# Gate product of the last feed-forward as seven block products of 256 columns, added up by VectorE

## The diff under test

The gate product of a task is made of seven products of blocks of 256 (input rows) x 256 (weight rows, token columns), each two 128-row tiles deep: in the code two matmuls of 256 columns each. Four sums of blocks of the gate weights (once for a set) and four of the inputs (once for a group of tokens) are made by GpSimd. The products use the two banks of the gate in turn, one each. ScalarE copies the first out and applies silu to the third; VectorE adds the other five to what is held in SBUF, and one silu on ScalarE over 768 numbers a row follows the last of them. Up gets steps of its own (`GU`), after the gate products; the multiplication with up and the sums of the result move there with it. The wait of a pair value on the copy that frees its buffer is moved from one copy back to two.

```diff
         def g1(task, part):
-                task.gate = self.use("pp", ("act",), 2)
+                task.gate = []
                 task.up = self.use("sc", ("dve",), 2)
-            self.add("G1", task=task, part=part)
+            s = self.add("G1", task=task, part=part)
+            s.gate = []
+            for k in range(2 * part, min(2 * part + 2, 7)):
+                s.gate += self.use("pp", ("act",) if k in (0, 2) else ("dve",), 1)
+            task.gate += s.gate
+
+        def up(task, c):
+
+            self.add("GU", task=task, part=c)
...
             for part in range(3):
                 if following:
                     g1(following, part + 1)
+                if following and part == 2:
+                    up(following, 0)
                 g2(task, part)
+            if following:
+                up(following, 1)
             self.finish_norm()
...
+                if st.kind == "LNT" and st.stage == 4:
+                    b11, b12, b21, b22 = last_blocks(st.group)
+                    t = block_sums(st.group)
+                    pool.wait_ge(by_act["tr"], st.tr[-1].act)
+                    pool.tensor_tensor(t[0], b12, b11, ALU.subtract).then_inc(s_bsum, 1)
...
+                if sums_ahead is not None:
+                    sub = sums_ahead
+                    a11, a12, a21, a22 = by_quarter(dq[sub % 3][:, 0:1024].rearrange("p (c n) -> p c n", c=KC))
+                    t = gate_sums_of(sub)
+                    pool.wait_ge(s_dqd, 3 * sub + 1)
+                    pool.tensor_tensor(t[:, 0], a21, a22, ALU.add).then_inc(s_gwsum, 1)
...
-                if st.kind == "G1" and st.part == 3:
+                if st.kind == "GU" and st.part == 1:
                     task = st.task
                     h = hgate[:, task.n % 2]
...
-                        act.wait_ge(s_pick, n - 1)
+                        act.wait_ge(s_pick, n - 2 if n >= early_pairs + 3 else n - 1)
...
                     act.wait_ge(full["pp"], u.n + 1)
-                    act.activation(silu[:, task.n % 2, st.part // 2, :], bank("pp", u)[:, :],
-                                   ACT.Silu).then_inc(by_act["pp"], 1)
+                    if st.part == 0:
+                        act.activation(gate_held_first[:, r, :], bank("pp", u)[:, 0:256],
+                                       ACT.Copy).then_inc(by_act["pp"], 1)
+                    else:
+                        act.activation(silu_flat[:, r, 0:256], bank("pp", u)[:, 0:256],
+                                       ACT.Silu).then_inc(by_act["pp"], 1)
+                if st.kind == "G1" and st.part == 3:
+                    rest = silu_flat[:, st.task.n % 2, 256:1024]
+                    act.wait_ge(by_dve["pp"], st.gate[0].dve)
+                    act.activation(rest, rest, ACT.Silu).then_inc(s_silu, 1)
...
+                if st.kind == "G1":
+                    task = st.task
+                    first, flat = gate_held_first[:, task.n % 2, :], silu_flat[:, task.n % 2, :]
+                    c22, c21, c12 = flat[:, 768:1024], flat[:, 512:768], flat[:, 256:512]
+                    adds = {1: (first, first), 3: (c22, first), 4: (c22, c22), 5: (c21, first), 6: (c12, first)}
...
+                        dve.wait_ge(full["pp"], u.n + 1)
...
+                        dve.tensor_tensor(dst, other, bank("pp", u)[:, 0:256], ALU.add).then_inc(by_dve["pp"], 1)
+                if st.kind == "GU":
+                    task = st.task
+                    c = st.part
                     if task.n >= 2:
                         dve.wait_ge(full["ou"], gate_tasks[task.n - 2].d[-1].n + 1)
                     dve.wait_ge(full["sc"], task.up[c].n + 1)
-                    dve.wait_ge(by_act["pp"], task.gate[c].act)
+                    dve.wait_ge(by_act["pp"], task.gate[2].act)
+                    dve.wait_ge(s_silu, task.n + 1)
...
-                    ring, u = (("pp", task.gate[c]), ("sc", task.up[c]))[which]
-                    ps = take(ring, u)
+                    for k, u in enumerate(st.gate, 2 * st.part):
+                        a, b = pairs[k]
+                        ps = take("pp", u)
+                        if k in (1, 3):
+                            pe.wait_ge(s_gwsum, 4 * task.sub + (2 if k == 1 else 4))
+                            pe.wait_ge(s_bsum, 4 * task.group + (2 if k == 1 else 4))
+                        fresh = k not in (2, 5, 6)
+                        for c in range(2):
+                            ins = pe.matmul(ps[:, 0:256], a[:, c, :], b[:, c, :, :], start=fresh and c == 0, stop=True,
+                                            skip_group_check=True)
+                        ins.then_inc(full["pp"], 1)
+                if st.kind == "GU":
+                    task = st.task
+                    c = st.part
+                    pe.wait_ge(s_dqd, 3 * task.sub + 2)
+                    w = dq[task.sub % 3][:, 1024:2048].rearrange("p (c n) -> p c n", c=KC)
+                    ps = take("sc", task.up[c])
                     product(ps[:, :], [(w[:, k, c * P:(c + 1) * P], x_cols(5, k, task.group))
-                                       for k in range(KC)]).then_inc(full[ring], 1)
+                                       for k in range(KC)]).then_inc(full["sc"], 1)
```

More of the change, by code:

```diff
@@ L503, in feed_forward_1 @@
             g1(tasks[0], part)
+        for c in range(2):
+            up(tasks[0], c)
         for i, task in enumerate(tasks):
@@ L632, in decoder_kernel @@
         hgate_sums = VR[:, :, :].rearrange("p r (k n) -> p r k n", k=4)
+        silu_flat = PTf.rearrange("p (r n) -> p r n", r=2)
+        gate_held_first = SUMf[:, 3072:3584].rearrange("p (r n) -> p r n", r=2)
         down_sums = Ef.rearrange("p (r k n) -> p r k n", r=2, k=4)
@@ L679, in w2_sums, with gate_sums_of, block_sums, last_blocks @@
             return wslot(wset)[:, 2048:3072].rearrange("p (k n) -> p k n", k=4)
+        def gate_sums_of(sub):
+            buf = W[:, 8192:9216] if sub % 2 else KR[:, 0:1024]
+            return buf.rearrange("p (k c n) -> p k c n", k=4, c=2)
+        def block_sums(group):
+            area = paired[:, :, group * GB:(group + 1) * GB, 0, :].rearrange("p k (c b) s -> p k c b s", c=2)
+            return [area[:, k] for k in range(4)]
+        def last_blocks(group):
+            at = group * GB
+            return [paired[:, 2 * r:2 * r + 2, at + h:at + h + 4, 1, :] for r in range(2) for h in (0, 4)]
+        def by_quarter(w):
+            return [w[:, 2 * r:2 * r + 2, c * P:(c + 1) * P] for c in range(2) for r in range(2)]
         def held_of(group):
@@ L762, in decoder_kernel @@
         s_gsum = sem("gate_sums_ready")
+        s_gwsum = sem("gate_weight_sums_ready")
+        s_bsum = sem("last_input_block_sums_ready")
+        s_silu = sem("silu_done")
         s_dsum = sem("down_weight_sums_ready")
@@ L1074, in _ @@
                     pool.tensor_tensor(t[:, 3, :], a12, t[:, 1, :], ALU.subtract).then_inc(s_hsum, 1)
+                if st.kind == "LNT" and st.stage == 4:
[3 more added lines that the diff above has]
+                    pool.tensor_tensor(t[0], b12, b11, ALU.subtract).then_inc(s_bsum, 1)
+                    pool.wait_ge(s_bsum, 4 * st.group + 1)
+                    pool.tensor_tensor(t[1], b22, t[0], ALU.subtract).then_inc(s_bsum, 1)
+                    pool.tensor_tensor(t[2], b22, b12, ALU.subtract).then_inc(s_bsum, 1)
+                    pool.wait_ge(s_bsum, 4 * st.group + 2)
+                    pool.tensor_tensor(t[3], b21, t[1], ALU.subtract).then_inc(s_bsum, 1)
+                sums_ahead = None
+                if st.kind == "D" and st.task is cross_tasks[-1] and st.tiles[0] == 0:
+                    sums_ahead = 0
+                    pool.wait_ge(full["sc"], st.sc_before)
+                if st.kind == "G1" and st.part == 0 and st.task.group == GROUPS - 1 and st.task.sub + 1 < FSETS:
+                    sums_ahead = st.task.sub + 1
+                    if sums_ahead == 1:
+                        pool.wait_ge(full["ou"], plan.set_done[n_sets - 1])
+                    else:
+                        pool.wait_ge(full["pp"], gate_tasks[GROUPS * (sums_ahead - 1) - 1].gate[-1].n + 1)
+                if sums_ahead is not None:
[4 more added lines that the diff above has]
+                    pool.tensor_tensor(t[:, 0], a21, a22, ALU.add).then_inc(s_gwsum, 1)
+                    pool.wait_ge(s_gwsum, 4 * sub + 1)
+                    pool.tensor_tensor(t[:, 1], t[:, 0], a11, ALU.subtract).then_inc(s_gwsum, 1)
+                    pool.tensor_tensor(t[:, 2], a11, a21, ALU.subtract).then_inc(s_gwsum, 1)
+                    pool.wait_ge(s_gwsum, 4 * sub + 2)
+                    pool.tensor_tensor(t[:, 3], a12, t[:, 1], ALU.subtract).then_inc(s_gwsum, 1)
                 if st.kind == "G1" and st.part == 0 and st.task.group == 0:
@@ L1155, in pair_values @@
                             last = gate_tasks[GROUPS * (s - 2) - 1]
-                            act.wait_ge(full["pp"], last.gate[1].n + 1)
```

(57 more changed lines are left out.)

## The computation

```python
def dequant_nf4(q, absmax, shape):
    w = NF4_CODE[q.reshape(-1)]
    w = w.reshape(-1, BLOCK) * absmax[:, None]
    return w.reshape(shape)
HD = x.shape[-1]          # 512
M = gate_q.shape[0]       # 1792
Wg = dequant_nf4(gate_q, gate_absmax, (M, HD))
Wu = dequant_nf4(up_q, up_absmax, (M, HD))
Wd = dequant_nf4(down_q, down_absmax, (HD, M))
g = jnp.einsum('bsh,mh->bsm', x, Wg)
u = jnp.einsum('bsh,mh->bsm', x, Wu)
h = jax.nn.silu(g) * u
return jnp.einsum('bsm,hm->bsh', h, Wd)
```

## Baseline

| | before |
|---|---|
| median time, us (lowest, highest of 3) | 3605.12 (3600.23, 3606.32) |
| profiled execution: its own time / span, us | 3606.36 / 3604.5 |
| TensorE busy, share of the span | 3481.1 us, 97% |
| VectorE busy | 2054.9 us, 57% |
| ScalarE busy | 1107.6 us, 31% |
| GpSimd busy | 1113.3 us, 31% |
| chain that ended last, share of TensorE | 90% |

### Its profile

One profiled execution on the slowest core, in us unless ns is written; L12 is line 12 of the kernel. 1 busy time (PEld: TensorE's weight loads), 2 busy tenths in 40 slices (PEclk: granted clock), 3 DMA queues, 4 the chain that ended last, 5 costly groups with the idle time before them and its releaser, 6 DMA issues.

```text
span 3604.5 us, 42611 instructions
## 1 busy us (share of the span) xinstructions
PE 3481.1 (97%) x15612; PEld 2248.5 (62%) x15640; DVE 2054.9 (57%) x3475; ACT 1107.6 (31%) x2019; POOL 1113.3 (31%) x1144
## 2 busy tenths in 40 slices
PE   7999999999999999989999889999999998999997
PEld 5665667666766776665666656665665664555554
DVE  6784444444444444455666778744464336888865
ACT  2443322222222222211111134434343334444420
POOL 4555443434334443421222345510011001121211
PEclk9999999999999999999999999999999999999999
DMA  5001000000000000010000000021010101111101
GB/s 186 30 1 41 1 30 1 30 1 30 1 30 30 1 30 1 12 39 12 12 24 13 30 26 13 1 50 37 18 37 21 43 1 35 36 36 47 35 18 47
DMA packets 88362, 97.86 MB, mean 27 GB/s; under 512 B 24384, under 2 KB 62656, under 8 KB 87520
## 3 DMA queue, kind: packets, MB, share of 16 engines
q1 hardware_dynamic: 88160, 95.14, 8.5%
HBM read 90.94 MB, written 4.19 MB: 26 GB/s over the span
## 4 chain that ended last, share of the span: by engine, by line
PE 90%; DVE 6%; issue 2%; ACT 1%; POOL 1%; DMA 0%; SPq 0%; DVEq 0%; POOLq 0%; another core or an unknown queue 0%; ACTq 0%
PE pp L1709 42%; PE ou L1865 11%; PE ou L1709 6%; PE sc L1709 5%; PE ou L1946 5%; PE ou L1977 5%; PE sc L1791 3%; PE tr L1809 3%; PE ou L1826 2%; PE ou L1844 2%; PE sc L1798 1%; PE sc L1780 1%; DVE small L1506 1%; PE sc L1910 1%; PE tr L1879 1%
## 5 line engine op out<-in xcount | busy, mean ns | idle before, releaser
L1709 PE MATMUL pp<-HT,W 128*128 128x512 f32 (+1 forms) x3840 | 1301.0, 491 | 22.1 <-DMA HT<-x_T 13.9
L1709 PEld LDWEIGHTS pp<-HT,W 128*128 128x128 f32 x3840 | 626.9, 192 | 567.4 <-issue 561.5
L1029 POOL TENSOR_TENSOR E<-E,small 128x512 f32<-128x512 f32 x256 | 264.3, 1053 | 1078.0 <-DVE small L1399 1078.0
L1001 POOL TENSOR_TENSOR SW<-SW,AUX 128x512 f32<-128x512 f32 x160 | 203.7, 1273 | 382.1 <-ACT SW L1139 382.0
L1138 ACT ACTIVATE SW<-pp 64x512 f32<-64x512 f32 x160 | 94.9, 593 | 657.1 <-PE pp L1709 657.0
L1709 PE MATMUL ou<-W,OT 128*128 128x512 f32 x640 | 285.4, 593 | 0.6 <-ACT OT L1290 0.6
L1144 ACT ACTIVATE E<-E 128x512 f32<-128x512 f32 x256 | 160.2, 629 | 376.8 <-DVE E L1508 375.5
L1448 DVE TENSOR_TENSOR QT<-pp,AUX 128x512 f32<-128x512 f32 x128 | 88.2, 689 | 304.7 <-ACT SW L1139 304.7
L1709 PEld LDWEIGHTS pp<-W,HT 128*128 128x128 f32 x1792 | 234.2, 191 | 16.3 <-issue 15.8
L1709 PE MATMUL pp<-W,HT 128*128 128x128 f32 (+1 forms) x1792 | 237.8, 290 | 0.0
L1506 DVE TENSOR_REDUCE small<-sc 128x8 f32<-128x512 f32 (+1 forms) x256 | 176.0, 687 | 91.7 <-PE sc L1780 45.9
(11 more groups left out here) (189 smaller groups left out, 5210.9 us busy)
## 6 DMA issues: line engine op xcount, KB each, us to landing
W<-cross_q SPq DMA_DIRECT2D x8, 1024.0 KB, 5.5
W<-cross_o SPq DMA_DIRECT2D x8, 1024.0 KB, 8.4
W<-cross_q SPq DMA_DIRECT2D x8, 768.0 KB, 4.8
W<-cross_o SPq DMA_DIRECT2D x8, 768.0 KB, 7.3
HT<-x_T SPq DMA_DIRECT2D x4, 1024.0 KB, 11.7
X<-x_tok SPq DMA_DIRECT2D x4, 1024.0 KB, 15.3
HT<-ctx_T SPq DMA_DIRECT2D x4, 1024.0 KB, 15.7
HT<-ctx_T SPq DMA_DIRECT2D x16, 256.0 KB, 4.9
```

Of the source, the lines that this page charges most:

```text
L1001: pool.tensor_tensor(sw3, sw3, sinv, ALU.mult).then_inc(s_swsin, 1)
L1029: pool.tensor_tensor(e3, e3, rinv[:, n % 4, 0:blocks].unsqueeze(2).to_broadcast([P, blocks, 512 // blocks]), ALU.mult).then_inc(s_prob, 1)
L1709: ins = pe.matmul(ps, lhsT, rhs, start=i == 0, stop=i == len(pairs) - 1)
```

## Measured

Slower: a run takes 1.3% more time than it did.

| | before | after |
|---|---|---|
| median time, us (lowest, highest) | 3605.47 (3600.23, 3606.32) | 3652.7 (3648.88, 3653.23) |
| ratio to before, 95% interval | | 1.0132 (1.0114, 1.0149) |
| span of the profiled execution, us | 3604.5 | 3650.6 |
| TensorE busy, us | 3481.1 | 3473.3 |
| VectorE busy, us | 2054.9 | 2100.7 |

What follows compares the result with a forecast made beforehand. The prediction took TensorE to bound the last stage, with VectorE left no slack. It summed +10 us for 20 tasks with pieces, -7 for eight others and some 3 for start and end to +6 us: 3610 us, range 3590 to 3627.

Steps and rivals of the forecast that it cites:

- Seven block products save 0.85 us of TensorE in a task: Gate on TensorE: from 16 long matmul records (6.8 us) to 28 short (5.95), 24 us over 28 tasks if nothing else waited.
- An add of 256 numbers takes 0.41 us: VectorE's five adds out of PSUM: each between 280 ns for 128 numbers and 685 for 512, 2.1 us more a task.
- VectorE's work rises to 18.7 of 18.8 us, with no slack left: VectorE in a task with pieces: 2.1 us of adds on 16.6, filling 18.7 of TensorE's new 18.8 us.
- VectorE waits about 1 us for the silu: Gate's end: VectorE waits for ScalarE's silu of 768 numbers, three quarters of a 1.14 us activation plus signalling.
- The last block product waits 1.5 us, and a task with pieces takes 20.1 us: Bank wait behind two VectorE pieces: half a microsecond a task above before, +10 us over 20 tasks.
- GpSimd's sums at the start and the late end cost 3 us: Last stage: GpSimd's input and weight sums at its start and up's later end in the last task, some 3 us.
- The eight tasks without pieces give 7 us back: Last stage: the eight tasks without pieces each gain 0.85 us, -7 us in the sum.
- The other side: waits fill each other's gaps, 19.0 us a task, 3588 us: TensorE's and VectorE's waits fill each other's gaps, ending at 3588 us; chance of faster by over 0.2%: 0.30.

## Review

### Why the prediction was wrong

The forecast was 3610 us (3590 to 3627), slower as the likeliest outcome; measured were 3652.7. The likeliest direction came true, and the wait it named, of the seventh block product for a bank that VectorE has not yet read, was there. Its sizes were too small, and it had neither the return half of the circle nor the layer norm at the start.

**The main cause.** TensorE and VectorE wait for each other in a circle. VectorE reads the gate's banks of PSUM, the memory that TensorE writes its products to, in order behind two pieces of the weight decoding (some 3.5 us); TensorE's seventh block product needs the bank of the fifth and waits for that read; up and the next gate products, issued behind the seventh, come late by as much, and VectorE, which needs them, waits in its turn. In the last stage TensorE waited 43.1 us for VectorE's adds. In the 18 tasks from the 5th to the 23rd of the 28 it waited 31.5 us for them (before the change it did not wait there at all), and VectorE 28.6 us for up and for the block products (before, 13.6 us for up). With only the first half of up issued ahead of the seventh product the kernel took 3626.9 us, 25.8 less; with only the pieces dealt out one by one 3628.4 us, 24.3 less; in both the 43.1 us became 3.4. In the first of these VectorE's 28.6 us went too. The second cause is the start of the stage: with the gate of the first four tasks in the old way the kernel took 3639.5 us, 13.2 less. That edit together with the half of up issued ahead gave 3612.8 us, still 8 over before.

**Step by step.**

- *Seven block products save 0.85 us of TensorE in a task.* Right. Where no weights are decoded any more, two tasks in a row took 18.95 us instead of 19.78: 0.83 less.
- *An add of 256 numbers takes 0.41 us.* Right: 410 ns. The silu of 768 took 843 ns.
- *VectorE's work rises to 18.7 of 18.8 us, with no slack left.* The size was near: 18.1 us a task in the 18 tasks. The weight given to it was wrong. With five adds of the same size more in each task of the kernel before, none of which held a bank, the kernel took 3605.8 us (ratio 1.0002, 0.9993 to 1.0011), with VectorE busy 47.4 of 50 us. Here a nearly full VectorE cost nothing as long as no engine waited for its adds; what mattered is that the adds hold TensorE's banks.
- *VectorE waits about 1 us for the silu.* Right: 13.1 us in 13 of the 18 tasks.
- *The last block product waits 1.5 us, and a task with pieces takes 20.1 us.* This is the first failed step. By the forecast's own terms, 19.6 less 0.85 and plus 1.5, it would be 20.3 and not 20.1. In the 18 tasks the wait was 31.5 us, 1.75 a task, and the task took 21.27 us. Starting from 19.78, less 0.85 and plus 1.75 leaves 20.7. The other 0.6 was not in the sum at all. Most of it can be read off single tasks: one without a stop took 18.95 us, and those with one stop of 1.20 us took 20.40, which is 0.24 us more than the two together. An estimate of where the 0.24 comes from: after a stop TensorE loses the overlap of successive matmuls, 379 - 213 = 0.17 us, and four records took 1.10 us and not 1.03. For 22 waits that is 5 us. And three times in these tasks the granted clock dropped to half, which cost by the same sum 1.3 to 1.7 us each, some 5 us. Together it is 0.6 us a task, as is missing.
- *GpSimd's sums at the start and the late end cost 3 us.* The second failed step, by 12 us and more: the 5th task was already 17.5 us late. The sum priced GpSimd's new work (TensorE waited for its sums of the inputs twice, 4.1 us in all), and not that VectorE, now the reader of five of seven products, had a layer norm to do first: one wait of 5.64 us in the first task alone. Five more waits for the adds, 7.1 us, are in the trace up to there. How the 17.5 us split by cause was not tried.
- *The eight tasks without pieces give 7 us back.* The third: from the 23rd task to the last the kernel lost 2.7 us more. The count was wrong to begin with: in the kernel before, the masked copies end in the 24th of 28 tasks, so only four are without them. Of these only two gained (18.95 us each). In the last two VectorE did a layer norm ahead of its reads again, with waits for its adds of 1.49, 0.77 and 1.90 us; they took 20.70 and 22.16 us.
- *The other side: waits fill each other's gaps, 19.0 us a task, 3588 us.* They did the opposite: a wait of TensorE delayed what VectorE would need next.

The three failed steps make the miss. At the forecast's half a microsecond a task the 18 tasks would have lost 9 us, and they lost 26.9; all the rest of the stage would have won 3 us, and it lost 20.2 (17.5 and 2.7).

The Trainium skill, Perfetto Trace Analysis, section Optimization Strategy, says that the same gap repeating on the engine that should be saturated can mean too few PSUM or SBUF buffers. The trace agrees on the sign: from one set of weights to the next TensorE's gap repeated as 1.20, 1.20, 0.50, 1.78 and about 2.64 us in four tasks, at a bank. But the gap went without a further bank, by a change of order alone.

### What to carry to other kernels

Before splitting a product into shorter ones, write down for each PSUM bank who reads it, what stands ahead of that read in the reader's queue, and how long TensorE's work between two uses of the bank lasts. Here the fewer columns were worth 0.85 us a task. Moving the reads from a ScalarE that was busy for 22 of 50 us to a VectorE with some 3.5 us of other work in front cost more than twice that. When two engines both show gaps and neither is full, look for a circle of waits, and try to issue work that the late engine will need next ahead of the instruction that waits. Here that took 25.8 of the 47 us away, and it did not make the split pay: the best kernel tried, with the first four tasks in the old way as well, was still 8 us slower than before.

### What the runs showed of the hardware

Short stops cost more than their length. Tasks of the changed kernel with a single stop of 1.20 us took 20.40 us, and those without a stop 18.95, so the stop cost 1.45. Some stops cost more. In the timeline of TensorE in the changed kernel, after a stop of 2.64 us, four records took 2.04 us where others take 1.03, and the granted clock of the stretch around it was 0.72 on average:

```profile
3209.79 2.04 PE L2066 MATMUL pp<-HT,KR 128*128 128x256 f32 x4 [2.64 <-DVE PT L1753]
```

```profile
3207.00:3213.00 6.00, 3.36 (x7) 2.16 (x7) 5.93 (x10) 3.14 (x3) 0.00 (x0) 0.72 0.07 12
```

The granted clock was 0.50 from 3210 to 3213 us: the records ran at the lower of the two levels, 1.2 GHz for 2.4. Another stop of 2.64 us, at 3295.77 us, was followed by four records in 1.10 us: the same stop need not cost the clock. The Trainium skill, TensorE: Matmul & The Clock Gate, section What's actually happening, calls the half rate the state of an idle array; the trace agrees that it follows a stop.

VectorE was nearly full at no cost. In the kernel before with five more adds a task on VectorE it was busy for 281.7 of the 300 us from 3150 to 3450 us, 94%, and TensorE had not one gap.
